# Weight loading moved into the sort, list rows treated in pieces, and list loads interleaved with list writes in a graph network's first stages

### Which function is being tuned?

```python
def _L0_gnn_ref(H, row, col, num_nodes):
    Hn = H / jnp.maximum(jnp.sqrt(jnp.sum(H * H, axis=1, keepdims=True)), 1e-12)
    scores = jnp.sum(Hn[row] * Hn[col], axis=1)
    m = jax.ops.segment_max(scores, row, num_segments=num_nodes)
    e = jnp.exp(scores - m[row])
    s = jax.ops.segment_sum(e, row, num_segments=num_nodes)
    attn = e / s[row]
    return jax.ops.segment_sum(attn[:, None] * H[col], row, num_segments=num_nodes)

h = jnp.maximum(_layernorm(x, axis=-1), 0.0)
x = x + _L0_gnn_ref(h, src, dst, 12500)      # edges grouped by source
...
x = x + _L1_gnn_ref(h, edge_index, ...)      # two GAT convolutions, edges grouped by target
...
x = x + _L2_gnn_ref(h, edge_index, L2_gnn_W, L2_gnn_b)                  # GCN
...
x = x + _L3_gnn_ref(h, L3_gnn_r, L3_gnn_a, L3_gnn_Wa_w, ..., src, dst, edge_type_4)   # relational
```

### Which lines change?

There are four parts. The weight loads go to SyncE's queue at the start of the sort, the memsets for them in front of VectorE's part of the sort and the small operations on them behind it; the weights' own stage is gone. The source lists' treatment in `leave_out` runs over seven pieces of 14 blocks, each of which waits only for its own gathers; the handling of overlong lists (`overflow`) comes after the filling of both kinds of list. Four blocks instead of 14 are written before the edge loop, by SyncE, beside the opening of the layer, and 94 instead of 84 in the loop. And in the loop a list load alternates with the writing of one block.

```diff
-FIRST = BLOCKS - 42 * WRITTEN
+FIRST = BLOCKS - 47 * WRITTEN
...
-def sort_edges(nc, k, s, info, rank_i):
+def sort_edges(nc, k, a, s, info, rank_i):
...
+        w = Weights(nc, k, m)
...
         @block.sync
         def _(sp):
+            load_weights(sp, k, a, w)
+            sp.wait_ge(w.dummy_set, 1)
+            for name, tile in w.dummy.items():
+                sp.dma_start(k.tables[name][NPAD:ROWS, :], tile[:, :]).then_inc(w.dummy_out, 16)
             sp.wait_ge(scattered, 16 * (BLOCKS - TOLD))
...
         @block.vector
         def _(dve):
             ch = Chain(dve, step)
+            clear_weights(nc, dve, ch, k, w)
...
             dve.sem_inc(in_order, 1)
+            make_weights(nc, dve, ch, k, w)
...
+            pe.wait_ge(w.loaded, w.LOADS * 16)
+            for j, name in enumerate(("Wa_w", "lin_w")):
+                for h in range(2):
+                    last = nc.tensor.transpose(w.p_w[:, 2 * j + h, :], ...)
+            last.then_inc(w.wide_turned, 1)
...
-        step, blocks_ready, wide_in = m.sem("step"), m.sem("blocks_ready"), m.sem("wide_in")
+        step, blocks_ready = m.sem("step"), m.sem("blocks_ready")
+        wide_in = [m.sem(f"wide_in{g}") for g in range(TURNS)]
...
-                    .then_inc(wide_in, 16)
+                    .then_inc(wide_in[b // GROUP], 16)
...
-            def leave_out(w):
+            def leave_out(w, blocks):
...
-                    dve.wait_ge(wide_in, 16 * BLOCKS)
+                    dve.wait_ge(wide_in[blocks.start // GROUP], 16 * GROUP)
...
+            def all_left_out(w):
...
+                step_of = GROUP if w.lists is k.at_src else BLOCKS
+                for b in range(0, BLOCKS, step_of):
+                    leave_out(w, slice(b, b + step_of))
...
             for w in made:
-                leave_out(w)
+                all_left_out(w)
                 places(w)
                 fill(w)
+            for w in made:
                 overflow(w)
...
-                    load_lists(nc, sp, lists, part, r, i, lists.chunk_tab, r.columns, False)
-                    write_blocks(nc, sp, lists, b, b + WRITTEN, src_written)
+                    for s in range(STAGES):
+                        load_stage(sp, part, r, i, s, lists.chunk_tab, r.columns)
+                        write_block(nc, sp, lists, b + s, src_written)
                 sp.wait_ge(src_written, written_before(sp, lists, BLOCKS, 5) * 16)
                 sp.sem_inc(r.tick, 1)
                 with sp.Fori(WRITE_TURNS, both) as i:
-                    load_lists(nc, sp, lists, part, r, i, lists.chunk_tab, r.columns, False)
                     b = (i - WRITE_TURNS) * WRITTEN
-                    write_blocks(nc, sp, k.at_dst, b, b + WRITTEN, dst_written)
+                    for s in range(STAGES):
+                        load_stage(sp, part, r, i, s, lists.chunk_tab, r.columns)
+                        write_block(nc, sp, k.at_dst, b + s, dst_written)
...
 def cosine_open(nc, k, state, own_hn, size):
...
+        @block.sync
+        def _(sp):
+            write_blocks(nc, sp, k.at_src, 0, FIRST, written)
+            sp.wait_ge(written, written_before(sp, k.at_src, FIRST, 4) * 16)
+            sp.sem_inc(tick, 1)
...
-                sort_edges(nc, k, s, info, rank_i)
+                sort_edges(nc, k, a, s, info, rank_i)
...
             build_chunks(nc, k, x, h)
-            load_weights(nc, k, a, k.at_src, FIRST)
             first_layer(nc, k, x, h)
```

More of the change, by code:

```diff
@@ L521, in _ @@
                 .then_inc(keys_out, 16)
+            sp.wait_ge(w.dummy_out, 16 * len(w.dummy))
             sp.wait_ge(keys_out, 16)
@@ L579, in _ @@
                     last.then_inc(turned, 1)
+            pe.wait_ge(w.loaded, w.LOADS * 16)
+            for j, name in enumerate(("Wa_w", "lin_w")):
+                for h in range(2):
+                    last = nc.tensor.transpose(w.p_w[:, 2 * j + h, :],
+                                               w.wide[name][:, h, :, :].rearrange("o c i -> o (c i)"),
+                                               k.ident[0:D, 0:D])
+            last.then_inc(w.wide_turned, 1)
 class Lists:
@@ L691, in _ @@
             slot = bc(k.iota[:, 0:WIDE].unsqueeze(1), [P, BLOCKS, WIDE])
-            def leave_out(w):
-                deg_r, loop = w.lists.deg_r, w.lists.loop
+            def leave_out(w, blocks):
+                loop, n = w.lists.loop[:, blocks], blocks.stop - blocks.start
+                tt = nc.vector.tensor_tensor
+                valid_b, code_b, mine_b, seen_b, wide_b = (t[:, blocks, :] for t in (valid, code, mine, seen, w.wide))
+                per_slot_b = lambda t: bc(t[:, blocks].unsqueeze(2), [P, n, WIDE])
+                ch.add(tt(valid_b, bc(k.iota[:, 0:WIDE].unsqueeze(1), [P, n, WIDE]), per_slot_b(few), ALU.is_lt))
+                if w.lists is k.at_src:
+                    dve.wait_ge(wide_in[blocks.start // GROUP], 16 * GROUP)
+                ch.link(nc.vector.tensor_copy(v2(code_b), low_half(v2(wide_b))[:, 0:2 * n * WIDE:2]))
+                apart = wide_b.bitcast(F32)
+                ch.link(tt(apart, code_b, per_slot_b(node4), ALU.subtract))
+                ch.link(nc.vector.scalar_tensor_tensor(out=v2(mine_b), in0=v2(apart), scalar=0.0, in1=v2(valid_b),
+                                                       op0=ALU.is_ge, op1=ALU.mult))
+                ch.link(nc.vector.scalar_tensor_tensor(out=v2(mine_b), in0=v2(apart), scalar=float(TYPES),
+                                                       in1=v2(mine_b), op0=ALU.is_lt, op1=ALU.mult))
+                ch.link(nc.vector.memset(valid_b[:, :, 0:1], 0.0))
+                ch.link(nc.vector.tensor_tensor_scan(v2(seen_b), v2(valid_b), v2(mine_b), 0.0, ALU.mult, ALU.max))
+                ch.link(nc.vector.tensor_reduce(loop, seen_b, AX, ALU.max))
+                if w.lists is k.at_dst:
+                    ch.add(nc.vector.tensor_copy(mine_b[:, :, 0:1], seen_b[:, :, 0:1]))
+                    ch.link(tt(mine_b[:, :, 1:WIDE], seen_b[:, :, 1:WIDE], seen_b[:, :, 0:WIDE - 1], ALU.subtract))
+                    ch.link(nc.vector.scalar_tensor_tensor(out=v2(mine_b), in0=v2(mine_b), scalar=0.0, in1=v2(apart),
+                                                           op0=ALU.max, op1=ALU.mult))
+                    ch.link(nc.vector.tensor_reduce(type_of[:, :], mine_b, AX, ALU.add))
+                    ch.link(tt(k.loop_type[:, :, :], bc(k.iota[:, 0:TYPES].unsqueeze(1), [P, BLOCKS, TYPES]),
+                               bc(type_of[:, :].unsqueeze(2), [P, BLOCKS, TYPES]), ALU.is_equal))
+                ch.link(nc.vector.tensor_copy(v2(mine_b), v2(code_b)))
+                ch.link(nc.vector.copy_predicated(mine_b[:, :, 0:WIDE - 1], seen_b[:, :, 0:WIDE - 1].bitcast(I32),
+                                                  code_b[:, :, 1:WIDE]))
@@ L697, in leave_out @@
+            def all_left_out(w):
+                deg_r = w.lists.deg_r
                 tt = nc.vector.tensor_tensor
@@ L699, in leave_out @@
                 ch.link(tt(few[:, :], few[:, :], deg_r[:, :], ALU.mult))
-                ch.add(tt(valid[:, :, :], slot, per_slot(few), ALU.is_lt))
-                if w.lists is k.at_src:
-                    dve.wait_ge(wide_in, 16 * BLOCKS)
[L703 to L724, removed]
+                step_of = GROUP if w.lists is k.at_src else BLOCKS
+                for b in range(0, BLOCKS, step_of):
+                    leave_out(w, slice(b, b + step_of))
@@ L725, in leave_out @@
+                ch.link(tt(deg_r[:, :], deg_r[:, :], w.lists.loop[:, :], ALU.subtract))
                 dve.sem_inc(w.deg_ready, 1)
@@ L885, in _ @@
                                      w.tail[:, :, :]).then_inc(tail_out, 16)
-                row_i = w.lists.row_i
+            for w in made:
+                tab, ctl_i, row_i = w.lists.chunk_tab, w.lists.ctl_i, w.lists.row_i
                 long_blocks = sp.value_load(ctl_i[0:1, 2:3], min_val=1, max_val=BLOCKS)
@@ L903, in _, with write_block @@
             sp.wait_ge(tail_out, 16 * 4 * RING * len(made))
+def write_block(nc, sp, lists, b, written):
+    row_i, tab, rows = lists.row_i, lists.chunk_tab, lists.rows
+    n_b = sp.value_load(row_i[0:1, 2, bass.ds(b, 1)], min_val=1, max_val=WCH)
+    c_b = sp.value_load(row_i[0:1, 1, bass.ds(b, 1)], min_val=0, max_val=CHUNKS - 16)
+    with sp.Fori(0, n_b) as c:
+        sp.dma_start(tab[bass.ds(chunk_at(nc, c_b + c), 1)].rearrange("a p c -> p a c"),
+                     rows[:, bass.ds(b, 1), bass.ds(c, 1), :].rearrange("p a b c -> p (a b) c"))\
+            .then_inc(written, 16)
+    place = sp.value_load(row_i[0:1, 7, bass.ds(b, 1)], min_val=1, max_val=WCH - 1)
+    short = sp.value_load(row_i[0:1, 6, bass.ds(b, 1)], min_val=SHORT_AT, max_val=TABLE - 1)
+    sp.dma_start(tab[bass.ds(chunk_at(nc, short), 1)].rearrange("a p c -> p a c"),
+                 rows[:, bass.ds(b, 1), bass.ds(place, 1), :].rearrange("p a b c -> p (a b) c"))\
+        .then_inc(written, 16)
```

(151 more changed lines are left out.)

### What did one profiled run look like?

One profiled execution on the slowest core, in us unless ns is written; L12 is line 12 of the kernel. 1 busy time (PEld: TensorE's weight loads), 2 busy tenths in 40 slices (PEclk: granted clock), 3 DMA queues, 4 the chain that ended last, 5 costly groups with the idle time before them and its releaser, 6 DMA issues. The chain is left out here.

```text
span 12836.8 us, 105365 instructions
## 1 busy us (share of the span) xinstructions
PE 2045.9 (16%) x7272; PEld 1361.4 (11%) x7272; DVE 6219.7 (48%) x20547; ACT 1599.0 (12%) x5545; POOL 8577.9 (67%) x8805
## 2 busy tenths in 40 slices
PE   8910000000001000000000000002111123333334
PEld 6710000000000000000000000001000012222223
DVE  9967333333353555444444444322222247777765
ACT  0000000000001000000000000001000024444443
POOL 0047377677756777777677777677777757777775
PEclk9985555555555555555555555555555555555555
DMA  0011144433311222222112111112222224444442
GB/s 11 0 44 29 11 27 27 26 29 29 28 20 28 34 33 34 34 34 35 24 28 30 29 29 29 25 32 69 51 51 51 51 76 108 108 107 108 108 102 62
DMA packets 1005636, 574.61 MB, mean 45 GB/s; under 512 B 756955, under 2 KB 854764, under 8 KB 1005082
## 3 DMA queue, kind: packets, MB, share of 16 engines
q0 software_dynamic: 307520, 409.04, 20.3%
q1 hardware_dynamic: 579939, 100.82, 4.7%
q10 hardware_dynamic: 118000, 63.24, 1.7%
HBM read 485.98 MB, written 86.35 MB: 45 GB/s over the span
## 5 line engine op out<-in xcount | busy, mean ns | idle before, releaser
L977 POOL DMA_INDIRECT got<-gat_tab,list x3280 | 3125.2, 953 | 1157.4 <-issue 974.0
L977 POOL DMA_INDIRECT got<-rel_tab,list x1640 | 1637.5, 998 | 655.7 <-issue 451.9
L977 POOL DMA_INDIRECT got<-h_tab,list x1640 | 1566.9, 955 | 732.5 <-issue 492.5
L977 POOL DMA_INDIRECT got<-gcn_tab,list x1640 | 1560.8, 952 | 575.6 <-issue 492.7
L1778 DVE TENSOR_REDUCE chunk_sum<-got 128x64 f32<-128x256 f32 (+1 forms) x436 | 239.6, 550 | 1443.4 <-DMA got<-gcn_tab,list 1311.1
L1074 DVE TENSOR_TENSOR prod<-got,h 128x256 f32<-128x256 f32 (+1 forms) x436 | 179.2, 411 | 1282.2 <-DMA got<-h_tab,list 1088.8
L2299 PE MATMUL p_gate<-got,ident 128*128 128x256 f32 (+1 forms) x872 | 510.5, 689 | 1378.5 <-DVE gate L2136 1373.9
L1467 DVE COPY e<-top 128x4 f32 (+1 forms) x872 | 186.6, 214 | 1111.5 <-DMA got<-gat_tab,list 872.3
L1712 PE MATMUL p_t<-ident,hg 128*128 128x128 f32 x98 | 24.6, 429 | 3979.6 <-DVEq L1590 2014.5
L1643 ACT ACTIVATE p<-e 128x20 f32<-128x20 f32 (+3 forms) x872 | 185.4, 213 | 3652.6 <-DVE e L1486 3502.7
L323 PE MATMUL counts<-xh 125*128 125x98 bf16 x3400 | 602.9, 356 | 49.2 <-DVE xh L275 49.2
(11 more groups left out here) (467 smaller groups left out, 7945.5 us busy)
## 6 DMA issues: line engine op xcount, KB each, us to landing
own<-own_tab SPq DMA_DIRECT2D x436, 160.5 KB, 2.4
got<-gat_tab,list POOLq DMA_INDIRECT x3280
rel_tab<-rows ACTq DMA_DIRECT2D x98, 386.0 KB, 2.9
got<-h_tab,list POOLq DMA_INDIRECT x1640
got<-gcn_tab,list POOLq DMA_INDIRECT x1640
got<-rel_tab,list POOLq DMA_INDIRECT x1640
own_tab<-own ACTq DMA_DIRECT2D x98, 160.5 KB, 3.4
chunks_dst<-rows_dst SPq DMA_DIRECT2D x480, 4.5 KB
```

The source lines that it names most:

```text
L977: pool.indirect_dma_start(r.got[:, q, j, :], None, table, at(r.lists[s][:, c, j:j + 1]))\
```

### How fast was the old version?

| | before |
|---|---|
| median of 3 runs | 12817.77 us |
| lowest and highest run | 12816.28, 12840.14 us |
| profiled execution, its span | 12836.8 us |
| busy: GpSimd | 8577.9 us, 67% |
| busy: VectorE | 6219.7 us, 48% |
| busy: TensorE matmul, ScalarE | 2045.9 us, 1599.0 us |
| gathers of the cosine layer (h_tab) | 1640, 1566.9 us busy, 732.5 us idle before them |

### Did it help?

Faster: a run takes 1.3% less time than it did.

| | before | changed |
|---|---|---|
| median of four runs | 12817.03 us | 12646.66 us |
| lowest and highest run | 12814.93, 12840.14 us | 12644.52, 12652.38 us |
| profiled execution's span | 12836.8 us | 12642.8 us |
| ratio, 95% interval | | 0.9865 (0.9853 to 0.9878) |

The change makes the kernel 170.4 us faster by the medians. The two profiled spans are 194.0 us apart, because the profiled execution of before was its slowest run and that of the changed kernel its fastest. The stages up to the end of the cosine layer's gathers explain 186.1 us of these 194.0; the other 7.9 us lie behind, where no code changed.

A forecast was written before the change was run, and what follows sets the result against it. Stages follow one another behind barriers, so a removed stage's time goes in full; in the edge loop GpSimd waits for SyncE's list loads. Sum: 83 - 5 + 5 + 40 = 123 us, giving 12,695 us, between 12,645 and 12,750.

The forecast's parts named there:

- The weights' stage, 83 us: Stage before the cosine layer, lasting as long as ScalarE's queue writes 14 blocks: with the way in, about 83 us go.
- Four blocks hidden beside VectorE's three operations: Opening of the layer: the four blocks still written ahead, about 22 us, are hidden beside three VectorE operations of 6.69 us.
- Weights' operations in the sort, 5 us lost: End of the sort, where VectorE waits 47.77 us: the weights' small operations clash with GpSimd's gathers, costing 5 us.
- The building, 5 us gained: Building of the lists: most source-list work, 1408.31 to about 1440 us, moves under the gathers in pieces; net 5 us gained.
- the later overflow handling: End of the building: the first list's overflow, until now finished under the gathers, costs some 7 us.
- the pieces push the last gather back: Building: gathers stretch from 0.94 to 3 to 6.65 us beside wide VectorE operations, so pieces delay the last gather.
- The edge loop, 40 us of 114.5 gained: GpSimd's list-load waits: alternating brings loads earlier, but SyncE's 22 us turn keeps its work; 40 of 114.5 us gained.
- The strongest way to slower: Weights' operations and pieces stall gathers; alternation delays second loads 2 us in 95 turns, giving back 190 us; slower: chance 0.02.

### Why was the prediction right about the direction and too small in size?

The prediction was 12,695 us, between 12,645 and 12,750, a gain of 123 us; the medians gave 12646.66 us, at the lower end of that range, a gain of 170.4 us. By the profiled executions 186.1 us came from the stages that the change touches. The main causes are two: in the main part of the cosine layer's edge loop (all but the short part of 136 us at its end) SyncE's queue hardly makes GpSimd wait for list loads any more (90.0 us), and the weights' stage is gone (82.4 us). The edge loop alone accounts for 50.0 of the 63 us by which 186.1 exceeds the forecast.

**The weights' stage, 83 us: right.** The stage took 82.4 us. With the weights put back into a stage of their own, without block writes, it took 34.8 us. The other 47.6 us were the price of the block writes beside them. With 14 blocks written ahead beside the opening instead of four, the opening grew by 62.2 us, to 91.3, and the loop got no shorter (1954.8 against 1953.6 us). So each half of the move matters, fewer blocks ahead and the loads elsewhere.

**Four blocks hidden beside VectorE's three operations: right.** The opening went from 27.2 to 29.1 us.

**Weights' operations in the sort, 5 us lost: too much.** The sort became 1.6 us longer. VectorE ends its part early there and waits for GpSimd's gathers; its idle time at the end fell from 47.77 to 40.10 us.

**The building, 5 us gained: too little.** It was 16.2 us. The prediction took 7 us off for the later overflow handling, which leaves 12 us for the pieces. Pieces bring 20.1 us: with the source lists treated whole the building took 247.3 us instead of 227.2. That is 3.9 us more than before the change, so the moved overflow handling costs 3.9 us, not 7. Nor was the first list's overflow "finished under" the gathers before: the last of the 98 was issued at 1400.81 us, and VectorE's first operation on what the overflow had fetched came after it:

```profile
1404.54 0.17 DVE L839 CAST x_code<-x_wide 128x4 f32<-128x4 uint16 x1 [81.67 <-DMA x_wide<-codes,x_first_i]
```

The prediction also argued that the pieces push the last gather back, without a number, from gathers of 3 to 6.65 us beside wide operations. The gathers beside one piece, and the next one after it, in the changed kernel's timeline:

```profile
1391.07 1.10 POOL L670 DMA_INDIRECT wide_src<-by_src,info_r  x1 [0.30 <-issue]
1392.47 1.02 POOL L670 DMA_INDIRECT wide_src<-by_src,info_r  x1 [0.30 <-issue]
1393.80 1.56 POOL L670 DMA_INDIRECT wide_src<-by_src,info_r  x1 [0.30 <-issue]
1395.66 0.94 POOL L670 DMA_INDIRECT wide_src<-by_src,info_r  x1 [0.30 <-issue]
```

These are consistent with a gather being held for the rest of the one operation that it meets. With operations of 0.4 to 1.1 us instead of 1.8 to 6.7 us that is 0.1 to 0.6 us, and the last gather, counted from the start of the building, came 2.8 us later with pieces than whole. The Trainium skill's page "SBUF — State Buffer", section "🔬 SBUF: two separate sides", says that VectorE and GpSimd take one shared port pair exclusively for a whole instruction, when VectorE's is in a 2-port mode, or has two SBUF inputs while GpSimd's reads SBUF. The trace agrees: a gather of 6.64 us, issued at 1266.48 us, lies beside a scan with two inputs of 6.69 us.

**The edge loop, 40 us of 114.5 gained: the step that failed.** It was 90.0 us. The mechanism was right: a list load came late because both blocks' writes stood in front of it, and alternating brought it forward. The size was wrong. The prediction said that SyncE's own turn lasted 22 us, from 2114.07 to 2136.33 us, against 20 us of gathers, "and its work stays"; so most of the waits would stay as well. Those 22.3 us weren't all work. In them SyncE waited 2.9 us for the second load's half of the buffers and 1.5 us for the last chunk writes to land; 17.9 us were issuing, less than the 20 us of the gathers. The queue wasn't full; it waited while it had writes to issue. An inner loop around the two block writes was in it as well, which the change drops and the prediction did not count. In the changed kernel the same four-chunk blocks go through the queue in turns of 19.8 us.

The runs price the two, the alternation and the dropped inner loop: with both loads first but no inner loop the main part of the loop took 2015.6 us against 1953.6, so the alternation is worth 62.0 us; putting the inner loop back as well gives 2045.9 us, another 30.3 us. In the other order, alternation with the inner loop kept takes 1972.3 us: 73.6 us for the alternation and 18.7 us for the inner loop. GpSimd's list waits in the main part go the same way through the four, from 95.0 us (old loops) over 65.5 (no inner loop) and 30.3 (alternation, inner loop kept) to 15.0 us (changed). In the kernel before they were 97.6 us, so 82.6 of the 90.0 us are list waits; the other 7.4 us lie in GpSimd's shorter gaps between gathers, and no run isolates their cause.

The reason is one queue with two kinds of work in order. SyncE issues in the program's order: a list load comes after the block writes ahead of it, and a block write comes after a list load that waits for its buffer. With both loads first, the second load's wait holds two blocks back, and then two blocks stand in front of the next first load. With one block after each load, a load comes at every half turn, as the buffers do.

**The strongest way to slower did not happen.** It had the second load 2 us late in each of 95 turns. That load stands 9.1 us after the first, behind one block, and is needed 10 us after it; GpSimd's list waits in the main part together are 15.0 us.

**What stays open.** The profiled stages add up to more than the medians give (186.1 against 170.4 us). The main part of the loop repeats closely over executions (1953.6, 1954.8, 1952.2 and 1953.9 us in four kernels with the changed loops; 2043.6 and 2045.9 us with the old ones), so the surplus is hardly there. The stretch behind the last gather of the cosine layer, the same code in all eight profiled kernels, took anything from 9059.8 us (the changed kernel) to 9073.9 us, so that stretch alone moves by some 14 us without any change of code. No faster execution of before was profiled, and so no run shows where the surplus is.

### What carries over to other kernels?

When one queue issues both the loads that a loop waits for and writes that nothing waits for soon, spread the writes between the loads, at the step at which the load buffers come free. To tell a full queue from a waiting one, read the queue's own semaphore waits in the turn, or compare the gap between two neighbouring issues with the shortest such gap in the whole trace (1.06 us here for two list loads, against 2.49 to 4.03 us in the turns shown): what is above it is waiting, and part of it can go. A turn's length alone doesn't tell. And what is written ahead of a loop needs to be only as much as its first turns read: here ten more blocks cost 62 us ahead of the loop and at most 2 us inside it. The Trainium skill's page "Perfetto Trace Analysis", section "DMA Optimizations", suggests one issuing engine for loads and another for stores in loops; no run here tries that.

### What did the runs show of the hardware that was not expected?

- A loop around block writes on SyncE's queue costs 0.32 us a turn of two blocks when both loads come first (30.3 us in 95 turns). Two such loops of one pass a turn cost 0.20 us when loads and blocks alternate (18.7 us).
- While the source chunks are written, a turn's first list load waits until the chunk writes before it have landed. This cost SyncE 43.8 us in 41 turns of the kernel before and 26.6 us in 41 turns of the changed one, about 1.1 and 0.6 us each.
- VectorE's single-input reduction of 3.42 us does not stretch gathers as the two-input scan does. The changed kernel's timeline has, on VectorE:

```profile
1265.68 6.69 DVE L727 TENSOR_TENSOR_SCAN xh<-xh 128x3136 f32<-128x3136 f32 x1
1272.41 3.42 DVE L728 TENSOR_REDUCE loop_dst<-xh 128x98 f32<-128x3136 f32 x1
```

The gather issued at 1266.48 us, beside the scan, took 6.64 us; GpSimd's next two, beside the reduction, are short again:

```profile
1273.43 0.94 POOL L670 DMA_INDIRECT wide_src<-by_src,info_r  x1 [0.30 <-issue]
1274.68 0.94 POOL L670 DMA_INDIRECT wide_src<-by_src,info_r  x1 [0.30 <-issue]
```
